# Focused queries, keys and values from scaled fp16 parts instead of fp32 products

## The diff under test

The weights `w` are scaled by a power of two, found from their largest magnitude (a maximum on VectorE, a transpose and a broadcast product on TensorE), and split once into fp16 parts `wh` (ScalarE, step 2) and `wl` (VectorE, step 3). The rows of each focused tile are split straight from PSUM: `qh` by ScalarE, in place of half of the copy to `xo`, and `ql` by VectorE (`query_low`), called after the first accumulation of a step. Queries and values are each three fp16 products for both halves of the depth. The scale is undone on the values when they are copied out; for queries and keys the small constant is scaled along, and the normalisation takes the scale out.

```diff
+            def parts(f, out, cols):
+                for k in range(2):
+                    pe.matmul(out, qh[f % 2][:, k, :], wh[:, k, cols], start=(k == 0), stop=False)
+                    pe.matmul(out, qh[f % 2][:, k, :], wl[:, k, cols], start=False, stop=False)
+                    m = pe.matmul(out, ql[f % 2][:, k, :], wh[:, k, cols], start=False, stop=(k == 1))
+                return m
...
             def queries(f, c):
                 if f == 0:
-                    pe.wait_ge(loads[0], 16 * len(loads[1]))
-                pe.wait_ge(s["copied_wf"], c + 1)
+                    pe.wait_ge(s["wcut"], 2)
+                pe.wait_ge(s["qhigh"], f + 1)
+                pe.wait_ge(s["qlow"], f + 1)
...
-                for k in range(2):
-                    m = pe.matmul(query_bank(c)[:, :], xo[c % 2][:, 2 + k, :], w[:, k, 0:2 * D], start=(k == 0), stop=(k == 1))
-                m.then_inc(s["qk"], 1)
+                parts(f, query_bank(c)[:, :], slice(0, 2 * D)).then_inc(s["qk"], 1)
...
-                for k in range(2):
-                    m = pe.matmul(bank[2][:, 0:D], xo[c % 2][:, 2 + k, :], w[:, k, 2 * D:3 * D], start=(k == 0), stop=(k == 1))
-                m.then_inc(s["vv"], 1)
+                parts(f, bank[2][:, 0:D], slice(2 * D, 3 * D)).then_inc(s["vv"], 1)
...
+                if n == 1:
+                    weight_peak()
+                if n == 2:
+                    weight_peak_to_all()
                 if n < T and (f is not None or t is not None):
                     pe.wait_ge(s["copied_wf"], c)
+                    if f is not None and f >= 1:
+                        pe.wait_ge(s["qlow"], f)
...
-                e.copy(xo[c % 2][:, lo:hi, :], lane(c)[:, lo:hi, :]).then_inc(s["copied_wf"], 1)
+                f = c - PAIRS - LAG
+                some = slice(lo, 2 if 0 <= f < T else hi)
+                if some.start < some.stop:
+                    e.copy(xo[c % 2][:, some, :], lane(c)[:, some, :]).then_inc(s["copied_wf"], 1)
+                else:
+                    e.sem_inc(s["copied_wf"], 1)
+                if 0 <= f < T:
+                    if f >= 2:
+                        e.wait_ge(s["vv"], f - 1)
+                    e.activation(qh[f % 2][:, :, :], lane(c)[:, 2:4, :], ACT.Copy, scale=ROW_GAIN).then_inc(s["qhigh"], 1)
...
-                e.copy(v_ring[f % RING][:, :, 0:P], bank[2][:, 0:D].rearrange("p (j c) -> p j c", j=2)).then_inc(s["vout"], 1)
+                e.activation(v_ring[f % RING][:, :, 0:P], bank[2][:, 0:D].rearrange("p (j c) -> p j c", j=2), ACT.Copy,
+                             scale=wback[:, :]).then_inc(s["vout"], 1)
+
+            def weights_high():
+                e.wait_ge(s["wscale"], 7)
+                e.activation(wh[:, :, :], w[:, :, :], ACT.Copy, scale=wscale[:, :]).then_inc(s["wcut"], 1)
...
+                if n == 2:
+                    weights_high()
                 if n < T:
                     weigh(n, 3)
...
+            def query_low(f):
+                v.wait_ge(s["qhigh"], f + 1)
+                if f >= 2:
+                    v.wait_ge(s["vv"], f - 1)
+                v.scalar_tensor_tensor(ql[f % 2][:, :, :], lane(f + LAG + PAIRS)[:, 2:4, :], ROW_GAIN, qh[f % 2][:, :, :],
+                                       ALU.mult, ALU.subtract).then_inc(s["qlow"], 1)
+
+            def weight_scale(step):
+                if step == 0:
+                    v.wait_ge(loads[0], 16 * len(loads[1]))
+                    v.tensor_reduce(wpeak[:, :], w[:, :, :], AX.XY, ALU.max, apply_absolute_value=True).then_inc(s["wpeak"], 1)
+                if step == 1:
+                    v.wait_ge(s["wtop"], 1)
+                    v.tensor_reduce(wtop[:, :], ps_kv[0:1, 0, 0:P], AX.X, ALU.max).then_inc(s["wtop"], 1)
+                if step == 2:
+                    v.wait_ge(s["wall"], 1)
+                    c = Counted(v, s["wscale"])
+                    c(v.tensor_copy(wbound[:, :], ps_kv[:, 1, 0:1]))
+                    c.wait()
+                    power_scale(v, c, wbound[:, :], wfloor[:, :], wscale[:, :], wback[:, :])
+                    c(v.tensor_scalar(wback[:, :], wback[:, :], 1.0 / ROW_GAIN, None, ALU.mult))
+                    v.tensor_scalar(least[:, :], wscale[:, :], ROW_GAIN, EPS_FOCUS, ALU.mult, ALU.mult).then_inc(s["wall"], 1)
...
                 if n < T:
                     whole(accumulate(n, 0))
+                    if f is not None:
+                        query_low(f)
...
                     if n + 1 < T:
                         whole(mixture(n + 1))
+                    if n < 3:
+                        weight_scale(n)
+                    if n == 3:
+                        v.wait_ge(s["wall"], 2)
+                        v.wait_ge(s["wcut"], 1)
+                        v.scalar_tensor_tensor(wl[:, :, :], w[:, :, :], wscale[:, :], wh[:, :, :], ALU.mult, ALU.subtract)                         .then_inc(s["wcut"], 1)
+                    if n == T - 1:
+                        query_low(f + 1)
                 else:
                     relu(f)
+                    if f + 1 < T:
+                        query_low(f + 1)
...
```

More of the change, by code:

```diff
@@ L1416, in _, with projection_experts_queries @@
             g.wait_ge(s["aff"], 4 * T)
-def projection_experts_queries(prog, x, st, tmp, qf, wo, bo, gate, weh, wel, gain, iota, w, ps_kv, ident, loads,
+def projection_experts_queries(prog, x, st, tmp, qf, wo, bo, gate, weh, wel, gain, iota, w, ps_kv, ident, ones, loads,
                                ctx_gain, ctx_n, vh, vl):
@@ L1431, in projection_experts_queries @@
         "xe", "turned_e", "xt", "high", "low", "gate", "gused", "mix", "dif", "exp", "sum", "more", "stat",
-        "fsum", "fvar", "froot", "frows", "xf", "qk", "vv", "vout", "relu", "sq", "cube", "sums", "rs", "k", "q", "kv", "ones", "vh", "vl")}
+        "fsum", "fvar", "froot", "frows", "xf", "qk", "vv", "vout", "relu", "sq", "cube", "sums", "rs", "k", "q", "kv", "ones", "vh", "vl",
+        "wpeak", "wtop", "wall", "wscale", "wcut", "qhigh", "qlow")}
     s_made, s_free = ([fresh(prog, f"p{k}{i}") for i in range(4)] for k in ("made", "free"))
@@ L1448, in projection_experts_queries @@
         v_ring, k_ring = [sb(f"pv{r}", [P, 2, P + 1]) for r in range(RING)], [sb(f"pk{r}", [P, D]) for r in range(RING)]
+        wh, wl = (sb(f"pw{k}", [P, 2, 3 * D], F16) for k in ("high", "low"))
+        qh, ql = ([sb(f"pq{k}{p}", [P, 2, P], F16) for p in range(2)] for k in ("high", "low"))
+        wpeak, wtop = sb("pwpeak", [P, 1]), sb("pwtop", [1, 1])
+        wbound, wfloor, wscale, wback, least = (sb(f"pw{k}", [P, 1]) for k in ("bound", "floor", "scale", "back", "least"))
         turn_wf = cx.enter_context(nc.psum_tensor("pturn_wf", [P, 4, P], F32))
@@ L1576, in experts, with weight_peak, weight_peak_to_all @@
                 m.then_inc(s_made[i], 1)
+            def parts(f, out, cols):
[4 more added lines that the diff above has]
+                return m
+            def weight_peak():
+                pe.wait_ge(s["wpeak"], 1)
+                pe.transpose(ps_kv[0:1, 0, 0:P], wpeak[:, :], ident[:, :]).then_inc(s["wtop"], 1)
+            def weight_peak_to_all():
+                pe.wait_ge(s["wtop"], 2)
+                pe.matmul(ps_kv[:, 1, 0:1], ones[0:1, :], wtop[:, :], start=True, stop=True).then_inc(s["wall"], 1)
             def queries(f, c):
                 if f == 0:
-                    pe.wait_ge(loads[0], 16 * len(loads[1]))
-                pe.wait_ge(s["copied_wf"], c + 1)
+                    pe.wait_ge(s["wcut"], 2)
+                pe.wait_ge(s["qhigh"], f + 1)
+                pe.wait_ge(s["qlow"], f + 1)
                 pe.wait_ge(s["res"], min(T, c - PAIRS + LEAD))
@@ L1650, in _ @@
                     else:
-                        pe.wait_ge(s["copied_wf"], c)
+                        pe.wait_ge(s["qlow"], f)
                     turn_pair(c + 1, None, xf[(f + 1) % 2])
@@ L1677, in copy_pair @@
                     e.wait_ge(s["wo"], 2 * c - 2 if c - 2 < PAIRS else min(T, c - 2 - PAIRS + LEAD + 1))
-                if c - 2 - PAIRS - LAG >= 0:
-                    e.wait_ge(s["vv"], c - 2 - PAIRS - LAG + 1)
-                e.copy(xo[c % 2][:, lo:hi, :], lane(c)[:, lo:hi, :]).then_inc(s["copied_wf"], 1)
+                f = c - PAIRS - LAG
[8 more added lines that the diff above has]
+                    e.activation(qh[f % 2][:, :, :], lane(c)[:, 2:4, :], ACT.Copy, scale=ROW_GAIN).then_inc(s["qhigh"], 1)
             def root(norms, g, wait, done):
@@ L1814, in low @@
                                        ALU.mult, ALU.subtract).then_inc(s["low"], 1)
+            def query_low(f):
[19 more added lines that the diff above has]
+                    v.tensor_scalar(least[:, :], wscale[:, :], ROW_GAIN, EPS_FOCUS, ALU.mult, ALU.mult).then_inc(s["wall"], 1)
+                    assert c.n == 7, c.n
             def mixture(n):
@@ L1873, in relu @@
                     v.wait_ge(s["cube"], f - 1)
```

(4 more changed lines are left out.)

## What the kernel has to compute

```python
def _L1_attn_ref(x, w_qkv, w_proj, b_proj, w_dwc, b_dwc):
    FOCUS = 3
    EPS = 1e-06
    def _norm_last(t):
        return t / jnp.sum(t, axis=-1, keepdims=True)
    ...
    qkv = jnp.einsum('bnc,oc->bno', x, w_qkv).reshape(B, N, 3, H, d)
    qkv = jnp.transpose(qkv, (2, 0, 3, 1, 4))
    q, k, v = (qkv[0], qkv[1], qkv[2])
    q = _norm_last(jax.nn.relu(q) + EPS)
    k = _norm_last(jax.nn.relu(k) + EPS)
    q = _norm_last(q ** FOCUS)
    k = _norm_last(k ** FOCUS)
    kv = jnp.einsum('bhnd,bhne->bhde', k, v)
    ...
```

## Baseline

| what | value |
|---|---|
| time, median of 3 | 1721.74 us (1693.71 to 1723.66) |
| profiled execution | 1691.73 us, span 1689.6 us, mean granted clock 0.991 |
| TensorE busy in the span | 1598.7 us (95%) |
| VectorE busy | 1520.1 us (90%) |
| ScalarE busy | 1307.5 us (77%) |
| GpSimd busy | 374.2 us (22%) |
| 1376 to 1440 us: TensorE, VectorE, ScalarE, GpSimd | 59.26, 50.29, 33.24, 25.65 us of 64 |
| weights of layer 1, first issue | at 1262.0 us |
| first and last queries | 1320.5 and 1436.3 us |

### Profiler output for the unedited kernel

One profiled execution on the slowest core, in us unless ns is written; L12 is line 12 of the kernel. 1 busy time (PEld: TensorE's weight loads), 2 busy tenths in 40 slices (PEclk: granted clock), 3 DMA queues, 4 the chain that ended last, 5 costly groups with the idle time before them and its releaser, 6 DMA issues. The chain is left out here.

```text
span 1689.6 us, 36467 instructions
## 1 busy us (share of the span) xinstructions
PE 1598.7 (95%) x14404; PEld 628.3 (37%) x14406; DVE 1520.1 (90%) x2222; ACT 1307.5 (77%) x2558; POOL 374.2 (22%) x627
## 2 busy tenths in 40 slices
PE   6999999999999999999999999999989999779986
PEld 3542222322232233223322222222235555647773
DVE  6899999999999999989899999999948887778876
ACT  4619889889888988998899999999975565545644
POOL 5800021222022212202201011010013443523300
PEclk9999999999999999999999999999999999999997
DMA  4000011011001100111211011010001000025561
GB/s 146 14 11 15 14 23 23 14 20 32 14 14 27 27 14 14 26 20 24 70 54 27 14 20 20 14 26 14 14 30 60 1 1 1 1 36 96 95 102 50
DMA packets 148025, 52.31 MB, mean 31 GB/s; under 512 B 137424, under 2 KB 146128, under 8 KB 147600
## 3 DMA queue, kind: packets, MB, share of 16 engines
q1 hardware_dynamic: 147152, 48.62, 14.1%
q10 hardware_dynamic: 704, 1.38, 0.2%
HBM read 14.07 MB, written 2.10 MB: 10 GB/s over the span
## 5 line engine op out<-in xcount | busy, mean ns | idle before, releaser
L881 ACT ACTIVATE work<-ps_s 128x512 f32<-128x512 f32 x1856 | 1005.3, 596 | 104.3 <-PE ps_s L758 77.4
L945 DVE TENSOR_REDUCE mxp<-ps_m 128x2 f32<-128x1024 f32 (+2 forms) x928 | 1048.6, 1201 | 30.4 <-PE ps_m L734 26.4
L784 PE MATMUL ps_av<-work,vst 128*32 128x256 f32 x7424 | 592.8, 391 | 14.8 <-ACT avs L888 12.3
L758 PE MATMUL ps_s<-qb,k_stack 50*128 50x512 f16 x1856 | 569.0, 382 | 0.5 <-ACT v_rows L895 0.3
L734 PE MATMUL ps_m<-k_stack,qa 48*128 48x512 f16 (+1 forms) x2048 | 529.0, 358 | 4.5 <-DVE mxp L945 2.1
L784 PEld LDWEIGHTS ps_av<-work,vst 128*32 128x32 f32 x7424 | 147.0, 108 | 385.5 <-ACT work L881 333.0
L758 PEld LDWEIGHTS ps_s<-qb,k_stack 50*128 50x128 f16 x1856 | 119.2, 94 | 377.5 <-ACT work L881 333.1
L612 POOL TENSOR_SCALAR mtmp<-negm 128x16 f32<-128x16 f32 x32 | 8.2, 255 | 555.5 <-DVE negm L950 555.4
L734 PEld LDWEIGHTS ps_m<-k_stack,qa 48*128 48x128 f16 x2048 | 106.8, 94 | 31.0 <-DVE mxp L945 26.3
L598 POOL COPY vst<-v_rows 128x1024 f32<-128x1024 f32 (+1 forms) x32 | 30.6, 956 | 137.7 <-PE ps_av L784 137.6
L1571 PE MATMUL pbank<-k_stack,pxh 128*128 128x512 f16 x128 | 48.7, 380 | 5.9 <-ACT pscaled L1720 3.3
(11 more groups left out here) (435 smaller groups left out, 1944.5 us busy)
## 6 DMA issues: line engine op xcount, KB each, us to landing
x_res<-in_x SPq DMA_DIRECT2D x4, 512.0 KB, 8.1
w_experts<-in_w_experts SPq DMA_DIRECT2D x1, 2048.0 KB, 8.1
out<-x_res SPq DMA_DIRECT2D x8, 256.0 KB, 2.1
v_rows<-in_ctx_c SPq DMA_DIRECT2D x1, 1664.0 KB, 7.4
work<-in_ctx_t SPq DMA_DIRECT2D x1, 1456.0 KB, 15.6
ctx_n<-in_ctx_n SPq DMA_DIRECT2D x1, 1248.0 KB, 7.8
w_qkv<-in_w_qkv ACTq DMA_DIRECT2D x1, 768.0 KB, 8.5
w_qkv<-in_w_qkv SPq DMA_DIRECT2D x1, 768.0 KB, 4.3
```

Source lines behind the costliest of these rows:

```text
L758: pe.matmul(ps_s[:, bank, :], STACKS[part(n)][rows, group(n) * PAIRS + j, t * P:t * P + P], qb[n % 2][rows, :, j, :], start=True, stop=Tru ...
L784: m = pe.matmul(ps_av[32 * h:32 * h + 32, cols], vst[n % 2][:, t, h, :], pbuf[(tau[n] + t) % 2][:, h, cols], start=(t == 0 and half == 0), ...
L881: a.activation(pbuf[g % 2][:, h, :], ps_s[:, b, :], ACT.Exp, scale=factor).then_inc(s["exp"], 1)
L945: v.tensor_reduce(dst, src, AX.X, ALU.max).then_inc(s["mred"], 1)
```

## Expected

The prediction took a ring through TensorE, VectorE and ScalarE, about 9.4 us per tile, as the bound. It added 8.5 us of waits and 6 us of weight preparation, about +14 us: 1735 us, range 1697 to 1745.

## Timing with the edit

New time over old: 1.0119, so slower.

| | before | changed |
|---|---|---|
| time, median of 10 | 1721.7 us (1691.93 to 1725.71) | 1742.08 us (1712.9 to 1743.8) |
| ratio, like with like | | 1.0119, 95% interval 1.0075 to 1.0162 |
| stage: first accumulation of expert tile 0 to last relu | 163.77 us | 185.70 us |

The change costs about 20 us. Many executions of the kernels of this study, of the one before too, pass a stretch near 100 us of the span at a lower granted clock and take some 25 to 31 us more; the profiled execution of the change is such a one and that of before is not, so the stage is compared from a mark of its own and times like with like.

What follows compares the result with a forecast made beforehand.

Steps and rivals of the forecast that it cites:

- the preparation of the weights: During the first four expert tiles, the weights' split adds VectorE and ScalarE work; 6 us visible, an estimate.
- The wait for the low part of the rows: Ten tiles beside experts: queries wait for `query_low` behind VectorE's accumulation, moving relu 0.85 us later; +8.5 us.
- TensorE's saving: Queries and values over 16 tiles: fp16 products shorten TensorE's work by at most 10 us; 0.42 us per tile's queries.
- The last six tiles: Tiles after those beside experts: little gain, as `query_low` fits where VectorE's cube waits for ScalarE's square.

## Review

### Why the prediction was right or wrong

**Direction and total.** The forecast was slower by 14 us and by under 1%, 1735 us within 1697 to 1745. It came out slower by 20 us (1742.08 against 1721.7 us), or 1.2%. The direction held. That the time lies in the range says little, as the range is 48 us wide. Two terms of the sum were mis-sized, one of them badly, and in opposite directions: in the stage that changes, the preparation of the weights cost 14.7 us where 6 were counted, and the waits in the steps behind it 7.0 where 8.5 were counted; the stage lost 21.9 us in all.

**The main cause: finding the weights' scale inside the running pipeline.** The forecast listed the operations that prepare the weights and estimated that 6 us of them would be visible, without a working. The preparation cost 14.7 us: the first six steps of the stage grew from 46.8 to 61.5 us. With a constant scale in place of the search, and both parts still made, they took 49.0 us, so 12.5 of the 14.7 go with the search, the slow clock behind its waits included, and 2.2 with the split. The operations of the search are short (1.75 us for the maximum, under 0.4 us each for the others). What costs is that every hop goes through an engine that works in order: TensorE stood 3.46 us ahead of the transpose of the maximum, 1.18 us ahead of the broadcast, and 4.04 us for a bank which ScalarE, itself waiting 2.60 us for the scale, had not yet freed. An estimate from the times of operations does not see such waits.

**The clock, a cost not in the sum at all.** Behind the waits of 3.46, 4.04 and 2.26 us TensorE's granted clock was 0.50, 0.57 and 0.61 in the next stretches of 4 to 6 us, against 1.00 in the same stage before, and behind the first of them fp16 products of 512 columns started 0.43 us apart instead of 0.22. With 45 idle products put into those waits the clock stayed at 1.00 and the stage became 5.5 us shorter. So more than a third of the preparation's cost, 5.5 of 14.7 us, is the slow clock; it is part of what goes with the search, not an addition to it. The Trainium skill, "TensorE: Matmul & The Clock Gate", section "Part 1: The HAM clock gate", gives two levels, 1.2 and 2.4 GHz, and start-to-start times of 426.7 and 215.7 ns for 512 columns; this trace agrees, with 0.43 and 0.22 us.

**The wait for the low part of the rows: mechanism right, but on half of the tiles.** The forecast said that the queries would idle 1.2 us a step, because VectorE makes the low part only after an accumulation, and that relu, which already waited for the queries, would move 0.85 us with all behind it, on each of ten tiles: 8.5 us. Its own lines give 0.77 (1.19 us of idling less 0.42 saved on the queries). Measured in a step where relu waits for the queries before and after: the queries wait 1.16 us, relu starts 0.91 us later behind the first accumulation (3.06 for 2.15), and the step takes 10.37 us for 9.44. The 0.1 us from the end of the low part to the first product make most of the difference to 0.77. But relu had waited for the queries on five of the ten tiles only. Those steps grew by 0.70 to 1.25 us, the others by 0.39 to 0.53, about the 0.42 us that VectorE's low part takes. So over the ten tiles 7.0 us were lost. With the low part made ahead of the accumulation, and nothing else altered, the same step took 9.44 us again, and the part of the stage from the first of these tiles on became 6.6 us shorter.

**TensorE's saving: it reached relu, and VectorE's new work took it back.** Six fp16 products take 1.29 us where the fp32 products took 1.72. The forecast put the saving over 16 tiles at up to 10 us and took none of it off beyond the 0.42 us within its wait. The kernel indeed became no shorter: with the search left out and the low part first, so that the added waits are largely gone, the stage still took 168.0 us against 163.8, with TensorE busy for 149.6 us instead of 154.3. The times in one step show why. With the low part first, relu waited 0.22 us for the queries instead of 0.69 and started 0.47 us earlier behind the first accumulation. Behind it VectorE makes the low part, and from relu to the next first accumulation 7.76 us passed instead of 7.29. What TensorE's saving is worth without that work on VectorE, no run shows. What there is to save is seen in the trace: one fp32 product of 512 columns took 0.86 us in two records of 0.43, as long as four fp16 products, so that three fp16 products save a quarter. The Trainium skill, "FP8 and Floating Point Precision", section "TensorE Precision Notes", speaks of four passes for true FP32, and the trace agrees, with 0.86 us against 0.22.

**The last six tiles: as forecast, little.** From the relu of the last tile beside experts to the last relu it took 25.74 us for 25.51, 0.2 us more. The low part runs while VectorE would wait for ScalarE's square: these waits fell from 5.2 to 2.5 us over the stage.

**What stays open.** Whether a given wait lowers the clock: the wait of 3.46 us did in the changed kernel and not when the preparation was added alone to the kernel before; the one of 2.26 or 2.47 us that the low part of the weights leaves did in two kernels and not in three others. The savings of the two corrections, made one by one, add up to within 2.9 us of the kernel with both, and that remainder lies in the first six steps, where the clock varies.

### What to carry to other kernels

A search for a scale (maximum, transpose, maximum, broadcast, reciprocal, cast) is a chain through three engines; put into a running pipeline it costs its waits and not its operations alone, here 12.5 us for under 5 us of work, so the scale is better known beforehand, as measured here, or sought where the engines idle anyway, which no run tried. Before splitting an fp32 product, look where the extra low part is made: one 0.42 us operation in the wrong order cost some 0.9 us in a step, more than the product saved, and in the right order VectorE's added work still took back what TensorE had saved there. And a wait on TensorE is priced with what its clock loses behind it.

### What the runs showed of the hardware that was not expected

Idle products in TensorE's waits made the kernel faster: 45 of them, and the stage fell from 185.7 to 180.2 us. The granted clock fell behind waits as short as 2.26 and 2.47 us, and it did not fall behind one of 3.46 us in the kernel to which the preparation alone was added, so two kernels with the same wait differ by 2.6 us in one step (11.14 and 8.52). The Trainium skill, "TensorE: Matmul & The Clock Gate", section "HAM oscillation — how this bites in real kernels", describes waits for transfers that put TensorE back to the lower clock for the work behind them; in these runs waits for VectorE and for ScalarE did so, as the 0.50 behind 3.46 us and the 0.57 behind 4.04 us show.
